# A selective scan with routed experts: odd tiles before the experts form (a-1)·B·x on VectorE alone, with more buffers and a zero fill issued by ScalarE

## What was changed

There are four parts. (1) On odd tiles below 36 (`DIRECT`) ScalarE no longer forms a-1 and GpSimd no longer multiplies it by x; VectorE forms (a-1)·B in one instruction and, behind the scan of the previous tile, multiplies by x in a second one. GpSimd restores the next x only when the last direct tile has used the old one. (2) Pieces have three load buffers, `target` has two rows, and to make room b2 has one buffer, loaded later, and the zeros live in the prologue's memory. (3) ScalarE issues the zero fill after its first four instructions, where SyncE issued it behind the weight loads. (4) The waits ahead of the additions to `acc` follow the order of the additions: block 0 waits for `acc` to be set, and the rows of chunk 0, which come after block 0, wait for block 0's additions.

```diff
@@ prologue
-    zero = keep["zero"]
+    zero = sb("zero", [P, D + META], F32)
...
     @block.sync
-        sp.wait_ge(zero_set, 1)
-        sp.dma_start(io["xs"].rearrange("(p r) d -> p r d", p=P),
-                     zero[:].unsqueeze(1).broadcast_to([P, NSLOT // P, D + META])).then_inc(
-                         keep["zeros_out"], 16)
...
     @block.scalar
         nc.scalar.activation(Wd[:, 0], stWd[:], ACT.Copy).then_inc(wd_hi, 1)
         nc.scalar.activation(Wr[:, 0], stWr[:], ACT.Copy).then_inc(wd_hi, 1)
+        act.wait_ge(zero_set, 1)
+        act.dma_start(io["xs"].rearrange("(p r) d -> p r d", p=P),
+                      zero[:].unsqueeze(1).broadcast_to([P, NSLOT // P, D + META])).then_inc(keep["zeros_out"], 16)
...
+        act.wait_ge(keep["zeros_out"], 16)
         act.wait_ge(gap_ready, 1)
@@ scan_and_experts
-W_BUF = HL_BUF = 2
+W_BUF, HL_BUF = 3, 2
+DIRECT = set(range(1, E0, 2))
+SPLIT_TILES = [g for g in range(TILE_N) if g not in DIRECT]
+RANK = {g: i for i, g in enumerate(SPLIT_TILES)}
-    b2 = sb("b2", [P, 2, D], F32)
+    b2 = sb("b2", [P, D], F32)
-    target = sb("target", [P, BS], U32)
+    target = sb("target", [P, 2, BS], U32)
...
+        def load_b2(b):
+            ex = expert_of(sp, keep, b)
+            if b >= 1:
+                sp.wait_ge(y_taken, b)
+            sp.dma_start(b2[:], io["b2"][bass.ds(ex, 1), :].broadcast_to([P, D])).then_inc(b2_in, 16)
...
         def less_one(g):
+            if g in DIRECT:
+                return
             act.wait_ge(a_ready, g + 1)
-            if g >= MR:
-                act.wait_ge(ux_done, g - MR + 1)
-            nc.scalar.activation(ax[:, g % MR], aexp[:, g % AR], ACT.Copy, bias=-1.0).then_inc(em1_done, 1)
+            k = RANK[g]
+            if k >= MR:
+                act.wait_ge(ux_done, SPLIT_TILES[k - MR] + 1)
+            nc.scalar.activation(ax[:, k % MR], aexp[:, g % AR], ACT.Copy, bias=-1.0).then_inc(em1_done, 1)
...
         def restore_x(c, hf):
-            if c or hf:
-                pool.wait_ge(ax_done, c * TILES + hf * N)
+            first = c * TILES + hf * N
+            if first:
+                pool.wait_ge(ax_done, sum(1 for g in range(first) if g not in DIRECT))
+                last = max(g for g in DIRECT if g < first)
+                if last >= first - N:
+                    pool.wait_ge(ux_done, last + 1)
...
         def times_x(g):
+            if g in DIRECT:
+                return
...
         def slot_data(b):
             pool.wait_ge(row_found, b + 1)
-            if b >= 1:
-                pool.wait_ge(added, (ADD["block", b - 1] + BS) * 16)
-            nc.gpsimd.tensor_copy(target[:], empty[:]).then_inc(target_set, 1)
+            if b >= 2:
+                pool.wait_ge(added, (ADD["block", b - 2] + BS) * 16)
+            nc.gpsimd.tensor_copy(target[:, b % 2], empty[:]).then_inc(target_set, 1)
...
         def add_block(b):
-            pool.wait_ge(added, ADD["block", b] * 16)
+            if ADD["block", b] == 0:
+                pool.wait_ge(acc_set, 16)
+            else:
+                pool.wait_ge(added, ADD["block", b] * 16)
...
         def add_rows(c):
             pool.wait_ge(turn_taken, USE["row", c, KC - 1] + 1)
-            if c == 0:
+            if ADD["row", c] == 0:
                 pool.wait_ge(acc_set, 16)
             else:
                 pool.wait_ge(added, ADD["row", c] * 16)
...
         def ux_op(g):
             bank = banks[b_bank[g]][:]
-            dve.wait_ge(ax_done, g + 1)
+            if g in DIRECT:
+                dve.wait_ge(a_ready, g + 1)
+                dve.wait_ge(B_ready, g + 1)
+                v.scalar_tensor_tensor(bank, aexp[:, g % AR], -1.0, bank, ALU.add, ALU.mult).then_inc(ub_done, 1)
+                return
+            dve.wait_ge(ax_done, RANK[g] + 1)
             dve.wait_ge(B_ready, g + 1)
...
+        def direct_op(g):
+            if g not in DIRECT:
+                return
+            c, hf, n = tile(g)
+            bank = banks[b_bank[g]][:]
+            dve.wait_ge(ub_done, sum(1 for k in DIRECT if k <= g))
+            dve.wait_ge(x32_done, c * KC + hf + 1)
+            v.tensor_tensor(bank, bank, x32[:], ALU.mult).then_inc(ux_done, 1)
...
             if g + 1 < TILE_N:
                 ux_op(g + 1)
             scan_op(g)
+            direct_op(g + 1)
             if g >= 1:
                 acc_op(g - 1)
             hc_op(g)
```

More of the change, by code:

```diff
@@ L657, in scan_and_experts @@
     C_ready = sem("C_ready")
+    ub_done = sem("ub_done")
     ux_done = sem("ux_done")
@@ L679, in scan_and_experts @@
     w2_in = sem("w2_in")
+    b2_in = sem("b2_in")
     xb_in = [sem("xb_in0"), sem("xb_in1")]
@@ L755, in load_w2 @@
                 sp.wait_ge(y_made, b)
-            if b >= 2:
-                sp.wait_ge(y_taken, b - 1)
             if b < E:
@@ L762, in load_w2 @@
                 .then_inc(w2_in, 16)
-            sp.dma_start(b2[:, b % 2], io["b2"][bass.ds(ex, 1), :].broadcast_to([P, D])).then_inc(w2_in, 16)
+        def load_b2(b):
[3 more added lines that the diff above has]
+            sp.dma_start(b2[:], io["b2"][bass.ds(ex, 1), :].broadcast_to([P, D])).then_inc(b2_in, 16)
         def load_slots(b):
@@ L794, in _ @@
                 load_w2(0)
+                load_b2(0)
+            b = TAKE_Y_AT.get(g - 2, NBLK)
+            if b + 1 < NBLK:
+                load_b2(b + 1)
             b = SLOT_DATA_AT.get(g - 2, NBLK)
@@ L903, in restore_x @@
         def restore_x(c, hf):
-            if c or hf:
-                pool.wait_ge(ax_done, c * TILES + hf * N)
+            first = c * TILES + hf * N
[4 more added lines that the diff above has]
+                    pool.wait_ge(ux_done, last + 1)
             nc.gpsimd.tensor_tensor(x32[:], xT[:, c, 0, hf], xT[:, c, 1, hf], ALU.add).then_inc(x32_done, 1)
         def times_x(g):
+            if g in DIRECT:
+                return
             c, hf, n = tile(g)
-            pool.wait_ge(em1_done, g + 1)
+            k = RANK[g]
+            pool.wait_ge(em1_done, k + 1)
             if n == 0:
                 pool.wait_ge(x32_done, c * KC + hf + 1)
-            nc.gpsimd.tensor_tensor(ax[:, g % MR], ax[:, g % MR], x32[:], ALU.mult).then_inc(ax_done, 1)
+            nc.gpsimd.tensor_tensor(ax[:, k % MR], ax[:, k % MR], x32[:], ALU.mult).then_inc(ax_done, 1)
         def add_delta(c, hf):
@@ L960, in add_block @@
             pool.wait_ge(target_set, b + 1)
-            pool.wait_ge(added, ADD["block", b] * 16)
+            if ADD["block", b] == 0:
+                pool.wait_ge(acc_set, 16)
+            else:
+                pool.wait_ge(added, ADD["block", b] * 16)
             for s in range(BS):
                 nc.gpsimd.indirect_dma_start(
-                    out=io["acc"], out_offset=bass.IndirectOffsetOnAxis(target[:, s:s + 1], 0),
+                    out=io["acc"], out_offset=bass.IndirectOffsetOnAxis(target[:, b % 2, s:s + 1], 0),
                     in_=yo[:, s], in_offset=None, compute_op=ALU.add).then_inc(added, 16)
@@ L1012, in ux_op @@
             bank = banks[b_bank[g]][:]
-            dve.wait_ge(ax_done, g + 1)
-            dve.wait_ge(B_ready, g + 1)
-            v.tensor_tensor(bank, ax[:, g % MR], bank, ALU.mult).then_inc(ux_done, 1)
+            if g in DIRECT:
[4 more added lines that the diff above has]
+            dve.wait_ge(ax_done, RANK[g] + 1)
+            dve.wait_ge(B_ready, g + 1)
+            v.tensor_tensor(bank, ax[:, RANK[g] % MR], bank, ALU.mult).then_inc(ux_done, 1)
+        def direct_op(g):
[6 more added lines that the diff above has]
+            v.tensor_tensor(bank, bank, x32[:], ALU.mult).then_inc(ux_done, 1)
         def scan_op(g):
@@ L1070, in take_y @@
             dve.wait_ge(y_made, b + 1)
+            dve.wait_ge(b2_in, (b + 1) * 16)
             if b >= 1:
@@ L1073, in take_y @@
             v.scalar_tensor_tensor(yo[:], Yps[:].rearrange("p (s d) -> p s d", d=D), 1.0 / WSCALE,
-                                   b2[:, b % 2].unsqueeze(1).broadcast_to([P, BS, D]), ALU.mult,
+                                   b2[:].unsqueeze(1).broadcast_to([P, BS, D]), ALU.mult,
                                    ALU.add).then_inc(y_taken, 1)
@@ L1177, in down @@
             if part == 0:
-                pe.wait_ge(w2_in, (b + 1) * 32)
+                pe.wait_ge(w2_in, (b + 1) * 16)
                 pe.wait_ge(lo_done, b * 2 + 2)
@@ L1247, in program @@
         kp("ident16", [P, P], F16)
-        kp("zero", [P, D + META], F32)
         kp("w", [P, 2, NT], F32)
```

## The computation

```python
def attn(x, A, W_delta, delta_bias, W_B, W_C):      # x (2, 2048, 256), N = 16 states per channel
    delta = softplus(einsum('bld,ed->ble', x, W_delta) + delta_bias)
    B_sel = einsum('bld,ed->ble', x, W_B).reshape(B_, L_, D_, N_)
    C_sel = einsum('bld,ed->ble', x, W_C).reshape(B_, L_, D_, N_)
    def step(h, inp):
        x_t, delta_t, B_t, C_t = inp
        A_bar = exp(delta_t[..., None] * A)
        B_bar = (A_bar - 1.0) / A * B_t
        h = A_bar * h + B_bar * x_t[..., None]
        return h, sum(h * C_t, axis=-1)
    return scan(step, zeros, (x, delta, B_sel, C_sel))

def ffn(x, W1, b1, W2, b2, Wr, br):                 # E = 8 experts, 256 -> 1024 -> 256, top 2
    scores = x @ Wr + br
    router_weights = softmax(where(top_2_of(scores), scores, -inf))
    h = gelu(einsum('td,edp->etp', x, W1) + b1)
    y = einsum('etp,epd->etd', h, W2) + b2
    return einsum('te,etd->td', router_weights, y)

xn = layernorm(x)
out = x + attn(xn, ...) + ffn(xn, ...)
```

## The kernel as it stood

| | |
|---|---|
| median of 3 runs | 1356.48 us (1352.69 to 1356.49) |
| profiled execution, its own time | 1352.18 us |
| its span | 1350.1 us |
| PE busy | 1189.0 us (88%) |
| DVE busy | 966.1 us (72%) |
| POOL busy | 889.8 us (66%) |
| ACT busy | 824.7 us (61%) |

### Profiler output for the unedited kernel

How to read it: one execution, slowest core, us unless ns; L and a number is a source line. 1 busy time by engine, 2 the same in 40 slices (tenths; PEclk the granted TensorE clock), 3 DMA queues, 4 the chain that set the end, 5 groups by cost and what they waited for, 6 DMA issues and landing times.

```text
span 1350.1 us, 22331 instructions
## 1 busy us (share of the span) xinstructions
PE 1189.0 (88%) x7674; PEld 733.2 (54%) x7674; DVE 966.1 (72%) x1320; ACT 824.7 (61%) x1383; POOL 889.8 (66%) x775
## 2 busy tenths in 40 slices
PE   1556767788797878999999999999999999999996
PEld 0432322445454545666666666666666666666652
DVE  6865877765874655777776776867768677777788
ACT  3643445577677657666656666577585766675631
POOL 2626888567777767666675656757766666657672
PEclk9988998989898989999999999999999999999998
DMA  6694223656665653434444344343543445434423
GB/s 204 198 257 116 72 93 125 239 196 211 186 221 189 208 168 107 122 118 118 110 124 124 88 130 128 110 104 117 138 126 88 120 122 133 106 107 124 96 55 140
DMA packets 87385, 186.95 MB, mean 138 GB/s; under 512 B 12784, under 2 KB 64880, under 8 KB 77168
## 3 DMA queue, kind: packets, MB, share of 16 engines
q1 hardware_dynamic: 69280, 163.19, 37.0%
q0 software_dynamic: 18000, 22.42, 10.4%
HBM read 135.48 MB, written 57.96 MB: 143 GB/s over the span
## 4 chain that ended last, share of the span: by engine, by line
PE 57%; POOL 8%; DMA 5%; issue 5%; DVE 3%; ACT 3%; SPq 0%; DVEq 0%; POOLq 0%; ACTq 0%
PE bank L1122 30%; PE bank L1171 13%; PE bank L1184 12%; POOL ax L914 3%; POOL whl L924 3%; DMA acc<-yo,target 3%; DMA wst<-in_W 2%; DVE hb L1028 2%; PE bank L1151 1%; PE bank L1196 1%; POOL k_x L936 1%; POOL hs_low L936 1%; DVE bank L1015 1%; POOL acc L963 1%; ACT ax L826 1%
## 5 line engine op out<-in xcount | busy, mean ns | idle before, releaser
L914 POOL TENSOR_TENSOR ax<-ax,x 128x512 f32<-128x512 f32 x256 | 328.1, 1289 | 242.9 <-ACT ax L826 240.6
L1122 PE MATMUL bank<-k_xT,k_WB 128*128 128x512 f16 x1536 | 383.5, 387 | 85.3 <-DVE hb L1028 69.4
L1015 DVE TENSOR_TENSOR bank<-ax,bank 128x512 f32<-128x512 f32 x256 | 177.7, 694 | 329.0 <-PE bank L1122 247.9
L1122 PE MATMUL bank<-k_xT,k_WC 128*128 128x512 f16 x1536 | 379.1, 383 | 0.8 <-DVE ysum L1049 0.8
L1122 PEld LDWEIGHTS bank<-k_xT,k_WB 128*128 128x128 f16 x1536 | 146.1, 99 | 245.3 <-DVE hb L1028 93.2
L1122 PEld LDWEIGHTS bank<-k_xT,k_WC 128*128 128x128 f16 x1536 | 151.9, 99 | 187.8 <-issue 9.5
L1028 DVE TENSOR_TENSOR_SCAN hb<-aexp,state,bank 128x512 f32<-128x512 f32 x192 | 244.4, 1273 | 0.0
L1171 PE MATMUL bank<-xbt,k_x 128*128 128x256 f16 x1872 | 223.5, 277 | 15.3 <-ACT k_x L864 15.3
L819 ACT ACTIVATE aexp<-k_dcur,k_A 128x512 f32<-128x512 f32 x256 | 180.9, 711 | 71.6 <-DVE hb L1028 66.8
L1171 PEld LDWEIGHTS bank<-xbt,k_x 128*128 128x128 f16 x1872 | 185.7, 99 | 57.5 <-ACT k_x L864 18.3
L1040 DVE SCALAR_TENSOR_TENSOR bank<-hb,k_rA,bank 128x512 f32<-128x512 f32 x240 | 179.7, 749 | 1.8
(11 more groups left out here) (142 smaller groups left out, 1277.8 us busy)
## 6 DMA issues: line engine op xcount, KB each, us to landing
k_x<-wsplit SPq DMA_DIRECT2D x78, 1024.0 KB, 4.8
wst<-in_W SPq DMA_DIRECT2D x32, 512.0 KB, 5.0
wsplit<-whl SPq DMA_DIRECT2D x32, 512.0 KB, 3.1
xs<-k_zero SPq DMA_DIRECT2D x1, 10140.0 KB, 46.1
xb<-xs SPq DMA_DIRECT2D x39, 260.0 KB, 4.7
b<-in_b SPq DMA_DIRECT2D x39, 128.0 KB
k_x<-in_x SPq DMA_DIRECT2D x4, 1024.0 KB, 9.8
stB<-in_WBT SPq DMA_DIRECT2D x8, 512.0 KB, 4.8
```

The costliest lines, as they stand in the source:

```text
L914: nc.gpsimd.tensor_tensor(ax[:, g % MR], ax[:, g % MR], x32[:], ALU.mult).then_inc(ax_done, 1)
L1015: v.tensor_tensor(bank, ax[:, g % MR], bank, ALU.mult).then_inc(ux_done, 1)
L1122: ins = mm(bank[:], W[:, a, kc, n, hf * P:(hf + 1) * P], xT[:, c, b, kc, :], start=(k == 1), stop=(k == 3 * KC))
```

## Expected

The prediction took GpSimd as pacing the stage ahead of the experts, VectorE as its bound after the change, and TensorE as full from 600 us: 1356.5 - 17 (that stage) - 14 (buffer waits) = 1325 us, range 1309 to 1342 us.

## Measured

The edit saved 4.6% of the run time.

The changed kernel takes 1293.18 us (median of 4 runs, 1288.31 to 1294.23) against 1354.59 us for the kernel before on the same chip: a ratio of 0.954, 95% interval 0.951 to 0.957. The profiled execution took 1294.23 us, with a span of 1292.5 us, 57.6 us shorter than before.

A forecast was written before the change was run, and what follows sets the result against it.

The forecast's parts named there:

- VectorE becomes the bound ahead of the experts, with a period of 3.4 us, which saves 11 us: Ahead of the experts, tiles 1 to 32: VectorE replaces GpSimd as the bound at about 3.4 us a tile, saving 11 us.
- 6 us more, because GpSimd's slack hides the piece splits: Ahead of the experts: GpSimd, its mean falling to 3.1 us, hides the weight piece splits, saving about 6 us more.
- The fill starts 40 us earlier and gains 6 us, less 3 us for contention: Before tile 1's scatters: a fill starting some 40 us earlier gains 6 us; weight loads sharing DMA engines cost about 3.
- Two waits at the restoring of x, 3 us: Ahead of the experts: two waits where x is restored were to cost about 3 us.
- The sum of the stage: Ahead of the experts: period, splits and fill, less restoring waits and load contention, were to net 17 us.
- The buffers recover 14 us of the waits: Third piece buffer and second target row attack waits of 27.2 us (ScalarE) and 10.1 us (GpSimd); 14 us counted.
- The first of GpSimd's waits for additions returns at the row addition of chunk 0: One of GpSimd's two accumulating-DMA waits (10.1 us together) returns, as chunk 0's row addition now waits for block 0.
- From 600 us on the gain is passed on unchanged: From 600 us on: TensorE is full, so the gain made earlier stays the same to the end.

## Afterwards

### Why the direction was right and the size wrong

**The main cause.** Two thirds of the gain, 39.9 of the 57.6 us by which the traces differ, come from the stretch in which experts run beside the splitting of their weights (tiles 43 to 84), and there from two waits that the change takes away: ScalarE's for the load of a weight piece, and GpSimd's for the additions to `acc`, ahead of writing their rows into `target`. With two piece buffers alone put back, the kernel took 1316.97 us where the changed kernel takes about 1290: 27 us. With one target row alone put back it took 1312.24 us: 22 us. With both it took 1338.45 us: 48 us of the 61. With the direct tiles alone taken out it took 1308.67 us: 18 us. (48 and 18 are 5 more than the 61. Two traces of the changed kernel differ by 4 us, and of the 14.8 us that the kernel with both put back is ahead of the kernel before at tile 36, 12.9 are left at the end.)

**"VectorE becomes the bound ahead of the experts, with a period of 3.4 us, which saves 11 us": right in mechanism, mis-sized.** Where no split falls, VectorE runs without a gap, but at 3.26 us a tile and not 3.4, against 3.75 before. The 31 steps from tile 1 to 32 give 31 x 0.49 = 15.2 us. The estimate took VectorE's own period as 3.07 us, from the start of the first instruction to the end of the last (the product at 120.65 us, which it calls the first, is the fourth, which changes nothing); but the next one starts 0.08 to 0.1 us before that end, and a plain tile takes 2.96 us from scan to scan. For the same reason the extra product of 0.67 us adds 0.58 us and not 0.66, and the fused product adds nothing beside the plain one (0.69 us against 0.69 to 0.70).

**"6 us more, because GpSimd's slack hides the piece splits": wrong.** GpSimd needs 6.32 us for two tiles and VectorE 6.52, so the slack is 0.1 us a tile, and a split takes 2.13 us. From tile 20 to 32, where the splits lie, 6.0 us were gained, and the shorter period alone makes 12 x 0.49 = 5.9. The three steps with a split in them took 5.2 to 5.4 us against 3.56 for a like step without one. The forecast had set GpSimd's 3.1 us rightly, but against a VectorE period that was too long.

**"The fill starts 40 us earlier and gains 6 us, less 3 us for contention": the wait went, the gain did not come.** The 5.67 us wait of the scatters is gone, but in a run with the early fill and no direct tiles, tile 1 starts only 0.5 us sooner than in the kernel before. The fill was issued at 18.5 us instead of 62.9 and ran beside the prologue's weight loads: the median load of B weights landed 9.9 us after its issue instead of 4.8, the fill took 61.5 us instead of 46.1, and the router's first instruction on VectorE came at 85.88 us instead of 81.59, 4.3 us later. With the fill alone put back behind the weight loads these took 4.8 us again, and that instruction came at 81.74 us. The Trainium skill states in "DMA: Bandwidth & Descriptors", section "Issuing engines are not separate DMA queues", that transfers issued by different engines run on the same 16 DMA engines and interleave. The trace agrees, with the 9.9 us against 4.8.

**"Two waits at the restoring of x, 3 us": a small loss, and in another place.** GpSimd waited for the last direct product at one of the two, 1.62 us, and the steps across them took 5.17 and 5.15 us where the kernel before took 5.05. What was lost, 1.7 us, came from tile 32 to 36, where no scatters are left: there the kernel before needed only 3.0 to 3.6 us a tile, and the extra product of the direct tiles 33 and 35 (0.58 us each) is longer work and nothing gained. The rest of the 1.7 is not traced to a cause. The sum of the stage was near, 15.9 us against 17, but by luck, as errors nearly cancel: about 4 us more in the period, 6 less in the splits, 2.5 less in the fill, 3 not lost at the restoring of x, 1.7 lost behind tile 32, and 1.3 more at tile 1 (its scan starts at 115.70 us, and at 117.03 without direct tiles).

**"The buffers recover 14 us of the waits": the term that failed.** It measured 39.9 us between tile 43 and tile 84, 26 more than forecast. Two errors lie in it. First, the waits were read from 96 to 400 us, and the last piece is scaled at 501 us. Over the stretch from 257 to 560 us the kernel before has twice and three times as much:

```profile
ACT wst L836 <- DMA wst<-in_W: 55.4, 12, 10.7
...
POOL target L951 <- DMA acc<-yo,target: 30.7, 7, 7.3
```

Second, the waits were discounted too far: 14 of 37.3 us were counted, 38%, because GpSimd and the gelus were thought to be close behind, and 39.9 of 86.1 us came back, 46%, though the changed kernel has a new wait of 18.5 us in 9 for the stores of pieces. At 38% the waits of the whole stretch would have given 32 us, so 18 of the missing 26 us come from the window and 8 from the discount. The runs that put waits back agree: 43.9 us more waiting for loads made tile 84 come 22.5 us later, 35.2 us for additions 16.5, and 88.4 us of both 43.2, each time about half.

The two waits held the same loop at different places. Here is ScalarE's in the kernel before, with GpSimd's split of piece k and the load that SyncE issues behind it:

```profile
274.93 2.14 POOL L924 TENSOR_TENSOR whl<-wst,whl 128x1024 f16<-128x1024 f32 x1
275.49 1.04 ACT L842 ACTIVATE whl<-wst 128x1024 f16<-128x1024 f32 x1
277.50 0.42 SPq L723 DMA_DIRECT2D wst<-in_W  x1
281.86 1.06 ACT L836 ACTIVATE wst<-wst 128x1024 f32<-128x1024 f32 x1 [5.33 <-DMA wst<-in_W]
```

ScalarE scales piece k+2 two steps after piece k, but its load is issued only when GpSimd has split piece k, three steps after. In between ScalarE forms neither a nor a-1, which GpSimd and VectorE need. And here GpSimd's, which waits for additions that it has itself just issued:

```profile
469.99 1.55 POOL L963 DMA_INDIRECT acc<-yo,target  x1 [0.30 <-issue]
...
479.35 0.19 POOL L951 CAST target<-empty 128x2 uint32<-128x2 f32 x1 [7.28 <-DMA acc<-yo,target]
```

A wait on ScalarE for a load and one on GpSimd for an addition come one after the other within a block: in the kernel before the waits for loads end at 314.47, 351.09 and 386.68 us, and those for additions at 333.80, 371.73 and 404.08. So they add: with each put back alone tile 84 comes 22.5 and 16.5 us later, with both 43.2.

**"The first of GpSimd's waits for additions returns at the row addition of chunk 0": it did not.** That row addition starts 6.1 us after block 0's last addition is issued, and GpSimd had other work in between:

```profile
301.33 1.58 POOL L990 DMA_INDIRECT acc<-yo,target  x1 [0.30 <-issue]
...
305.35 1.26 POOL L938 TENSOR_TENSOR ax<-ax,x 128x512 f32<-128x512 f32 x1 [1.80 <-ACT ax L843]
306.57 2.13 POOL L960 TENSOR_TENSOR k_x<-k_x 128x1024 f16<-128x1024 f32 x1
309.04 1.41 POOL L1000 DMA_DIRECT2D acc<-base  x1 [0.34 <-issue]
```

**"From 600 us on the gain is passed on unchanged": right.** From tile 84 to the end it grew by 1.8 us, while TensorE was busy 300.00 of 300 us from 600 to 900 us. GpSimd's wait for the additions still came in nearly every block in the run with one `target` row (91.6 us in 38 waits over the whole run), yet from tile 84 on it cost 1.8 us: only the stretch that TensorE didn't fill paid for it.

### What to carry to other kernels

Read the waits of a loop over the whole stretch in which the loop runs and end it where the loop's last instruction stands, not at a round number. Where one engine's step n waits for a load that another engine's step n+1 lets go, one more buffer can take most of that wait away: here it took 43.9 of 48.8 us, and about half of that came back as time, with or without the other wait beside it. Two such waits of different engines that come one after the other add, so they should not be discounted against each other. Before a transfer is moved forward out of a wait, look at what its new neighbours on the DMA engines are needed for.

### What the runs showed of the hardware that was not expected

A fill of 10,140 KB that ran beside 512 KB loads doubled their landing (median 4.8 to 9.9 us) and was itself stretched from 46.1 to 61.5 us; the mean DMA share over the first 81 us went from 0.70 to 1.00. On VectorE, successive instructions on 128x512 start 0.08 to 0.1 us before the last one's recorded end, so a row of starts, and not the sum of durations, gives the period. The two indirect additions of a block took GpSimd 1.6 us each to issue, and a wait for them right behind stood up to 7.3 us more.
